# Plain attentions of a four-layer decoder: context per tile of tokens with the row sums in it, in place of normalized probabilities and a context per batch element

## What was changed

The exponentials are turned without being normalized. The values get two columns of ones for each pair of heads (34 columns), so that the context of a tile, now with tokens as rows, comes with its row sums. VectorE inverts the sums and scales the context (128x256), TensorE turns that in two transposes, ScalarE copies it out, and the projection follows, tile by tile. The row sums and the multiplication on GpSimd are gone; GpSimd spreads both parts of the keys for the batch elements after the first, and clears 1088 elements a partition in place of 5120. The value tile is now `VB = sbuf(ctx, "VB", [P, B, NP, VW])` with `VW = 34`.

```diff
-VP = sbuf(ctx, "VP", [P, B, 2, 640])
+VB = sbuf(ctx, "VB", [P, B, NP, VW])
 QT = split(ctx, "QT", [P, 2, B * S])
 E = sbuf(ctx, "E", [P, 4, H * L])
-AT = sbuf(ctx, "AT", [P, 2, NP, S])
-CTS = sbuf(ctx, "CTS", [P, 2, 2, S])
-SM = sbuf(ctx, "SM", [P, 2, 3, H])
+AT = sbuf(ctx, "AT", [P, 2, NP, P])
+CN = sbuf(ctx, "CN", [P, 2, D])
+CTS = sbuf(ctx, "CTS", [P, 2, D])
+SM = sbuf(ctx, "SM", [P, 2, 2, H])
...
 QBANK = (TR[:, 0, :], TR[:, 1, :], CT[:, :], OP[:, :])
 VBANK = (TR[:, 1, :], CT[:, :])
-STEPS = T + 5
+CX = CT[:, 0:NP * VW].rearrange("p (q n) -> p q n", q=NP)
+CONTEXT, SUMS = CX[:, :, 0:32].rearrange("p q (a c) -> p q a c", a=2), CX[:, :, 32:34]
+STEPS = T + 2
...
         def turn(t):
-            pe.wait_ge(normed, t + 1)
+            pe.wait_ge(expd, t + 1)
             if t >= 1:
                 pe.wait_ge(at_out, t)
             for pair in range(NP):
                 last = pe.transpose(TR[:, pair // 4, (pair % 4) * P:(pair % 4 + 1) * P], E[:, t % 4, pair * P:(pair + 1) * P], IDENT[:, :])
             last.then_inc(turned, 1)
 
-        def context(b):
-            pe.wait_ge(at_out, TB * (b + 1))
-            if b == 0:
+        def context(t):
+            pe.wait_ge(at_out, t + 1)
+            if t == 0:
                 pe.wait_ge(v_out, 2 * B)
+                pe.wait_ge(q_lo, 4)
             else:
-                pe.wait_ge(ct_out, b)
-            for j in range(2):
-                for q in range(4):
-                    last = pe.matmul(CT[:, j * S:(j + 1) * S], VP[:, b, j, q * P:(q + 1) * P], AT[:, b % 2, 4 * j + q, :], start=q == 0, stop=q == 3)
+                pe.wait_ge(scaled, t)
+            for pair in range(NP):
+                last = pe.matmul(CX[:, pair, :], AT[:, t % 2, pair, :], VB[:, t // TB, pair, :], start=True, stop=True)
             last.then_inc(ctx_ps, 1)
 
-        def project(b):
-            pe.wait_ge(ct_out, b + 1)
-            if b >= 1:
-                pe.wait_ge(added, TB * b)
-            for t in range(TB * b, TB * (b + 1)):
-                for j in range(2):
-                    last = pe.matmul(OP[:, (t % 2) * D:(t % 2 + 1) * D], CTS[:, b % 2, j, (t % 2) * P:(t % 2 + 1) * P], QO[:, 2 + j, :], start=j == 0, stop=j == 1)
+        def turn_context(t):
+            pe.wait_ge(scaled, t + 1)
+            if t >= 1:
+                pe.wait_ge(added, t)
+            for j in range(KD):
+                last = pe.transpose(OP[:, j * P:(j + 1) * P], CN[:, t % 2, j * P:(j + 1) * P], IDENT[:, :])
+            last.then_inc(ct_turned, 1)
+
+        def project(t):
+            pe.wait_ge(ct_out, t + 1)
+            for j in range(KD):
+                last = pe.matmul(OP[:, D:2 * D], CTS[:, t % 2, j * P:(j + 1) * P], QO[:, 2 + j, :], start=j == 0, stop=j == KD - 1)
             last.then_inc(out_ps, 1)
 
-        for i in range(STEPS):
-            if i < T:
-                score(i)
-            if i >= 4 and i % 2 == 0 and (i - 4) // 2 < B:
-                context((i - 4) // 2)
-            if 2 <= i < T + 2:
-                turn(i - 2)
-            if i >= 5 and i % 2 == 1 and (i - 5) // 2 < B:
-                project((i - 5) // 2)
+        score(0)
+        score(1)
+        for i in range(1, STEPS):
+            if i <= T:
+                turn(i - 1)
+            if i >= 2:
+                turn_context(i - 2)
+            if i + 1 < T:
+                score(i + 1)
+            if i >= 2:
+                project(i - 2)
+            if i <= T:
+                context(i - 1)
...
         for i in range(STEPS):
-            if i >= 4 and i % 2 == 0 and (i - 4) // 2 < B:
-                b = (i - 4) // 2
-                act.wait_ge(ctx_ps, b + 1)
-                if b >= 2:
-                    act.wait_ge(out_ps, b - 1)
-                act.activation(CTS[:, b % 2, :, :].rearrange("p j n -> p (j n)"), CT[:, :], ACT.Copy).then_inc(ct_out, 1)
-            if 2 <= i < T + 2:
-                t = i - 2
-                act.wait_ge(turned, t + 1)
-                if t // TB >= 2:
-                    act.wait_ge(ctx_ps, t // TB - 1)
-                act.activation(AT[:, t // TB % 2, :, (t % TB) * P:(t % TB + 1) * P], TR[:, :, :].rearrange("p a (q n) -> p (a q) n", q=4), ACT.Copy).then_inc(at_out, 1)
             if i < T:
                 act.wait_ge(shifted, i + 1)
                 act.activation(E[:, i % 4, :], E[:, i % 4, :], ACT.Exp, scale=0.25).then_inc(expd, 1)
+            if 1 <= i <= T:
+                t = i - 1
+                act.wait_ge(turned, t + 1)
+                if t >= 2:
+                    act.wait_ge(ctx_ps, t - 1)
+                act.activation(AT[:, t % 2, :, :], TR[:, :, :].rearrange("p a (q n) -> p (a q) n", q=4), ACT.Copy).then_inc(at_out, 1)
+            if 2 <= i:
+                t = i - 2
+                act.wait_ge(ct_turned, t + 1)
+                if t >= 2:
+                    act.wait_ge(out_ps, t - 1)
+                act.activation(CTS[:, t % 2, :], OP[:, 0:D], ACT.Copy).then_inc(ct_out, 1)
 
     @block.gpsimd
     def _(pool):
         pool.wait_ge(w_hi, 1)
         pool.tensor_tensor(CWS[1][:, :], CW[:, :], CWS[0][:, :].bitcast(F32), ALU.subtract).then_inc(w_lo, 1)
-        pool.memset(VP[:, :, :, :].rearrange("p b j n -> p (b j n)"), 0.0).then_inc(v_clear, 1)
+        pool.memset(VB[:, :, :, :].rearrange("p b q n -> p (b q n)"), 0.0).then_inc(v_clear, 1)
+        pool.wait_ge(v_clear, 1)
+        for a in range(2):
+            pool.memset(VB[64 * a:64 * a + 64, :, :, 32 + a:33 + a], 1.0).then_inc(v_clear, 1)
+        pool.wait_ge(v_clear, 3)
         pool.wait_ge(w_hi, 2)
         pool.tensor_tensor(WQ[1][:, :, :], QO[:, 0:2, :], WQ[0][:, :, :].bitcast(F32), ALU.subtract).then_inc(w_lo, 1)
         pool.wait_ge(k_lo, 1)
         for b in range(B):
             for j in range(2):
+                if b > 0:
+                    pool.tensor_tensor(*spread(KB[0][:, b, j, :], KH[:, keys_at(b, j)])).then_inc(kb_hi, 1)
                 pool.tensor_tensor(*spread(KB[1][:, b, j, :], KL[:, keys_at(b, j)])).then_inc(kb_lo, 1)
-        for t in range(T):
-            pool.wait_ge(ssum, 2 * t + 2)
-            pool.tensor_tensor(wide(E[:, t % 4, :]), wide(E[:, t % 4, :]), SM[:, t % 2, 2, :].unsqueeze(2).broadcast_to((P, H, L)), ALU.mult).then_inc(normed, 1)
...
         def shift(t):
             dve.wait_ge(scored, t + 1)
-            if t >= 2:
-                dve.wait_ge(normed, t - 1)
             if t >= 4:
                 dve.wait_ge(turned, t - 3)
             dve.tensor_reduce(SM[:, t % 2, 0, :], wide(scores(t)), AX, ALU.max).then_inc(smax, 1)
             dve.wait_ge(smax, t + 1)
             dve.tensor_tensor(wide(E[:, t % 4, :]), wide(scores(t)), SM[:, t % 2, 0, :].unsqueeze(2).broadcast_to((P, H, L)), ALU.subtract).then_inc(shifted, 1)
 
-        def sums(t):
-            dve.wait_ge(expd, t + 1)
-            dve.tensor_reduce(SM[:, t % 2, 1, :], wide(E[:, t % 4, :]), AX, ALU.add).then_inc(ssum, 1)
-            dve.wait_ge(ssum, 2 * t + 1)
-            dve.reciprocal(SM[:, t % 2, 2, :], SM[:, t % 2, 1, :]).then_inc(ssum, 1)
+        def scale(t):
+            dve.wait_ge(ctx_ps, t + 1)
+            if t >= 2:
+                dve.wait_ge(ct_turned, t - 1)
+            dve.reciprocal(SM[:, t % 2, 1, :].rearrange("p (q a) -> p q a", a=2), SUMS).then_inc(inverse, 1)
+            dve.wait_ge(inverse, t + 1)
+            dve.tensor_tensor(CN[:, t % 2, :].rearrange("p (q a c) -> p q a c", q=NP, a=2), CONTEXT,
+                              SM[:, t % 2, 1, :].rearrange("p (q a) -> p q a", a=2).unsqueeze(3).broadcast_to((P, NP, 2, 16)), ALU.mult).then_inc(scaled, 1)
...
         for i in range(STEPS):
-            if 1 <= i <= T:
-                sums(i - 1)
+            if 2 <= i:
+                scale(i - 2)
             if i < T:
                 shift(i)
-            if i % 2 == 0 and i // 2 + 1 < B:
-                keys(i // 2 + 1)
-            if i >= 6 and i % 2 == 0:
-                add(i - 6)
-                add(i - 5)
+            if 2 <= i:
+                add(i - 2)
```

More of the change, by code:

```diff
@@ L1053, in plain_attend @@
         def plain_attend(tag, gate, CW, QO, MASKH):
+            VW = 34
             with ExitStack() as ctx:
@@ L1078, in plain_attend @@
                 scored = sem(ctx, f"{tag}_scored")
-                smax, shifted, expd, ssum, normed = (sem(ctx, f"{tag}_{s}") for s in ("row_max", "shifted", "exponentials", "row_sums", "probabilities"))
+                smax, shifted, expd = (sem(ctx, f"{tag}_{s}") for s in ("row_max", "shifted", "exponentials"))
                 turned, at_out = sem(ctx, f"{tag}_turned"), sem(ctx, f"{tag}_at_out")
-                ctx_ps, ct_out = sem(ctx, f"{tag}_context_in_psum"), sem(ctx, f"{tag}_context_out")
+                ctx_ps, inverse, scaled = (sem(ctx, f"{tag}_{s}") for s in ("context_in_psum", "sums_inverted", "context_scaled"))
+                ct_turned, ct_out = sem(ctx, f"{tag}_context_turned"), sem(ctx, f"{tag}_context_out")
```

(17 more changed lines are left out.)

## The computation

```python
def _L2_xattn_ref(q, latent_kv, Wq, Wkv_expand, Wout):
    B, S, H, NH, L = (2, 256, 256, 16, 64)
    ...
    qp = q @ Wq.T
    kv = latent_kv @ Wkv_expand.T
    k, v = jnp.split(kv, 2, axis=-1)
    ...
    scores = jnp.einsum('bhqd,bhkd->bhqk', qh, kh) * inv_sqrt_d
    ...
    scores = jnp.where(causal, scores, jnp.finfo(scores.dtype).min)
    attn = jax.nn.softmax(scores, axis=-1)
    out = jnp.einsum('bhqk,bhkd->bhqd', attn, vh)
    out = out.transpose(0, 2, 1, 3).reshape(b, sq, H)
    return out @ Wout.T
...
x = x + jnp.tanh(g_xattn[2]) * _L2_xattn_ref(_layernorm(x, axis=-1), ctx_512, L2_xattn_Wq, L2_xattn_Wkv_expand, L2_xattn_Wout)
```

## Where the time went without the edit

| | us |
|---|---|
| median of 3 runs | 1081.74 (1080.93 to 1086.36) |
| profiled execution, its own time | 1081.09 |
| its span in the trace | 1079.3 |
| TensorE busy in the span | 903.3 (84%) |
| mean of one in layer 3's loop: reciprocal, L1269 | 0.253 |
| gated addition to X, L1273 | 0.455 |
| copy of the context, two tiles, L1211 | 0.599 |
| 8 turns of a tile in a row, L1150 | 1.04 |
| 8 multiplications of a projection in a row, L1170 | 1.89 to 1.99 |
| 16 of a context in a row, L1161 | 3.62 |
| weight load of one of these, L1161 | 0.190 |

### Profiler output for the unedited kernel

The page is one execution under the profiler, slowest core; times in us unless marked ns, Lnnn a source line. Parts: engine busy times, 40 slices in busy tenths (PEclk is TensorE's granted clock), DMA queues, the critical chain, the costliest instruction groups (busy, mean ns, idle before and its releaser), DMA issues. The chain is left out here.

```text
span 1079.3 us, 14057 instructions
## 1 busy us (share of the span) xinstructions
PE 903.3 (84%) x4445; PEld 690.7 (64%) x4445; DVE 611.0 (57%) x1096; ACT 338.7 (31%) x601; POOL 441.9 (41%) x329
## 2 busy tenths in 40 slices
PE   1999999696699999999769959678257879899996
PEld 1888788595566666667559848556145755556664
DVE  5567777557633343443579788686788643222221
ACT  2243443322033333343333323343134331112111
POOL 2477665203168888674402210622272205022222
PEclk9899999796799999999979969699669989899999
DMA  6511110007835544656420010000100077222211
GB/s 230 175 42 51 74 41 1 1 2 274 311 73 86 82 73 80 147 77 179 136 79 1 1 35 1 1 0 1 44 0 1 1 309 285 84 44 40 38 32 10
DMA packets 38287, 84.77 MB, mean 79 GB/s; under 512 B 9693, under 2 KB 27485, under 8 KB 35582
## 3 DMA queue, kind: packets, MB, share of 16 engines
q1 hardware_dynamic: 22046, 64.63, 17.0%
q0 software_dynamic: 16176, 19.31, 10.9%
HBM read 71.23 MB, written 20.68 MB: 85 GB/s over the span
## 5 line engine op out<-in xcount | busy, mean ns | idle before, releaser
L2359 PE MATMUL ffn_GU<-ffn_W,ffn_XTB 128*128 x252 | 91.2, 485 | 1.8 <-DVE ffn_XTB L2268 1.3
L1842 PE MATMUL ffn_GU<-ffn_W,ffn_XTB 128*128 x184 | 85.0, 604 | 0.0
L1662 POOL DMA_INDIRECT out_x<-ffn_YB,ffn_XB x23 | 35.8, 1558 | 118.6 <-DVE ffn_YB L1791 111.9
L2068 POOL DMA_INDIRECT kept_MARKED<-scratch_rows,kept_IDX x63 | 62.7, 995 | 50.2 <-DMA scratch_rows<-ffn_WEIGHT 31.3
L2252 DVE TENSOR_TENSOR ffn_GB<-ffn_GU,ffn_BIAS 128x352 f32<-128x352 f32 x63 | 33.0, 524 | 87.8 <-PE ffn_GU L2359 77.2
L2359 PEld LDWEIGHTS ffn_GU<-ffn_W,ffn_XTB 128*128 128x128 f32 x252 | 43.7, 191 | 34.3 <-issue 20.2
L2390 PE MATMUL ffn_DN<-ffn_W,ffn_HT 96*128 x252 | 64.9, 379 | 0.0
L1869 PE MATMUL ffn_DN<-ffn_W,ffn_HT 128*128 (+1 forms) x248 | 60.6, 389 | 4.1 <-issue 3.3
L1780 DVE COPY ffn_XTB<-ffn_XP 128x256 f32<-128x256 f32 x23 | 9.8, 424 | 87.3 <-PE ffn_XP L1851 87.3
L2108 ACT ACTIVATE ffn_HG<-ffn_GB 128x176 f32<-128x176 f32 x63 | 22.0, 350 | 114.5 <-DVE ffn_GB L2252 64.7
L1842 PEld LDWEIGHTS ffn_GU<-ffn_W,ffn_XTB 128*128 128x128 f32 x184 | 33.1, 189 | 35.9 <-issue 33.3
(11 more groups left out here) (486 smaller groups left out, 2517.4 us busy)
## 6 DMA issues: line engine op xcount, KB each, us to landing
ffn_W<-in_f_w SPq DMA_DIRECT2D x9, 1536.0 KB, 6.7
ffn_W<-in_f_w SPq DMA_DIRECT2D x16, 608.0 KB, 17.9
attn_W<-in_L_pairs SPq DMA_DIRECT2D x8, 1088.0 KB, 5.0
scratch_rows<-in_rows_empty SPq DMA_DIRECT2D x1, 2967.0 KB, 14.8
ffn_XB<-scratch_rows SPq DMA_DIRECT2D x23, 129.0 KB, 2.1
ffn_BIAS<-in_f_bias SPq DMA_DIRECT2D x1, 2816.0 KB, 13.5
kept_STAGE<-in_f_w SPq DMA_DIRECT2D x1, 2048.0 KB, 8.4
kept_STAGE<-in_L_pairs SPq DMA_DIRECT2D x2, 768.0 KB, 6.3
```

The costliest lines, as they stand in the source:

```text
L1662: pool.indirect_dma_start(out[:, :], bass.IndirectOffsetOnAxis(ap=XB[:, i % NB, D:D + 1].bitcast(I32), axis=0), YB[:, i % 3, :], None, bou ...
L1842: last = pe.matmul(GU[:, m, :], x, weights(e, k * 2 * HID3 + m * HID3, HID3), start=k == 0, stop=k == KD - 1)
L2068: pool.indirect_dma_start(XB[:, i % NB, :], None, DR["rows0"][:, :], bass.IndirectOffsetOnAxis(ap=IDX[:, i:i + 1], axis=0)).then_inc(rows_ ...
L2359: last = pe.matmul(GU[:, n % 2, 0:2 * HID], XTB[:, i % 2, k * P:(k + 1) * P], flat[:, bass.ds(e * WIDTH0 + k * 2 * HID, 2 * HID)], start=k ...
```

## Measured

The edit cost 3.8% of the run time.

The kernel takes 1123.79 us (1119.70 to 1127.42) against 1082.05 before: a ratio of 1.038 (95% interval 1.036 to 1.040).

| us | before | after | difference |
|---|---|---|---|
| prologue, layer 2 | 23.25 | 18.71 | -4.5 |
| loop, layer 2 | 54.0 | 79.9 | +25.9 |
| prologue, layer 3 | 23.5 | 18.75 | -4.8 |
| loop, layer 3 | 55.7 | 78.2 | +22.5 |
| all else | | | 0.0 (-3.2 ahead of layer 2, +3.3 behind layer 3) |

What follows compares the result with a forecast made beforehand. VectorE's queue was taken to pace the loop before, a ring of queue orders after. Loop 4.3 us longer less prologue 2.5 made 1.8 for each of two attentions, 3.6 on 1081.74: 1085.5 us, range 1077 to 1094.

Steps and rivals of the forecast that it cites:

- the ring: Attention loop: queue orders on TensorE, ScalarE and VectorE close a cycle, about 7.4 us a turn in place of 4.97.
- its links: Loop: inversion and scaling 0.7, maximum and subtraction 2.4, exponential and copy 2.0, smaller copy 0.35, projection 0.5, context 1.1-1.6, waits 0.2 us.
- projection at 0.5 us: Loop, TensorE: the projection of a tile, waiting for ScalarE's copy, takes 0.5 us of each turn.
- context at 1.1 to 1.6: Loop, TensorE: eight context multiplications take 1.1 to 1.6 us, estimated between eight turns and eight loads of weights.
- its 8.3, 44 and 7.2 us for the loop: Loop: 8.3 us ahead of six turns, 44 us for the turns, 7.2 us for the last two tiles; 60.0 us stated.
- The end of the loop: Loop's last two tiles: 7.2 us, with the shorter chain behind the last tile already included.
- the prologue: Ahead of each loop: VectorE's normalization waits for GpSimd's clearing; clearing 1088 elements starts the queries some 2.5 us earlier.
- VectorE's queue paces the kernel: Loop before the change: VectorE's queue sets the step, with maxima of the third and fourth tile starting 4.97 us apart.
- The other side: Whole kernel: 1076 us if context multiplications run at the turns' pace and the prologue gains 3.4 us; faster, chance 0.13.

## Review

### Why the forecast was wrong in size: the ring was found, its links were undersized

**The main cause.** The change makes a ring of queue orders: the context of a tile is scaled by VectorE ahead of the next maximum and subtraction; ScalarE does the exponential of that subtraction ahead of its two copies; the projection waits for the second copy, and the next context stands behind the projection on TensorE. One turn takes 8.3 to 10.8 us in layer 3, where a step before took 4.97. With the exponential moved to the end of ScalarE's step, and no instruction added or taken away, the kernel took 1067.66 us in place of 1123.79, and TensorE was busy without a pause through steps of 5.22 and 5.67 us. The order alone is therefore worth 56 us, more than the whole loss of 41.7.

**Right: the ring itself, and that the time would rise.** The forecast put the ring at about 7.4 us a turn and the time at 1085.5 us, with chances of 0.44 for the same time and 0.43 for a slower one, so it held the direction only weakly. It named the links above in this order, and gave ScalarE 2.0 us and the maximum with the subtraction 2.4 us. The trace has 1.86 from the exponential's start to the second copy's (0.96 and 0.90), and 2.51 from the maximum's start to the exponential's.

**Failed: projection at 0.5 us and context at 1.1 to 1.6.** These are the two links that TensorE does. The trace has 0.97 us from the projection's start to the context's, and 1.87 to 1.97 for the context at the full clock. The forecast took a record of TensorE for a multiplication of the program, as the table of the profile before also called them. But these multiplications of two binary32 operands have two records each: the projection of a tile, two multiplications in the program, shows as x4, and the eight of a context as x16 (the eight turns of a tile show as x8). With the context at bfloat16 there are 8 records, done in 0.35 to 0.43 us. These two links, 0.5 and 0.3 to 0.8 us short, are why the turn at the full clock is 8.31 us and not 7.4; all others together took 5.43 us where 5.65 were put. The forecast's sums were a little off as well, too little to matter: its links add up to 7.25 to 7.75 us, and its 8.3, 44 and 7.2 us for the loop to 59.5 and not 60.0. The Trainium skill, in "FP8 and Floating Point Precision", section "TensorE Precision Notes", says that true FP32 takes 4 passes through the array. The trace before agrees: the 16 records of a context, 256 columns each, took 3.62 us and began 0.22 apart, and one record of 512 columns in the making of the queries takes 0.23. If that one is a single pass, each of the two records of a multiplication is as long as two passes of 256 columns (an estimate from these two rows).

**Failed: a lower clock was put at nothing.** Six turns of layer 3 took 9.26 us on average, not 8.31. In the stretch before the first context the granted clock was 1.00; in the steps it was 0.50 to 0.91, with TensorE waiting up to 3.3 us in a step for the copy ahead of the projection. With the exponential moved last, at the same work, it was 1.00 through the same six steps. The Trainium skill, in "TensorE: Matmul & The Clock Gate", section "HAM oscillation — how this bites in real kernels", tells of a loop whose waits for transfers make the clock fall again in each pass. The trace agrees, with waits for a copy in place of transfers: 0.91, 0.69, 0.88, 0.72 and 0.83 in steps one after the other. Over six turns the undersized links make some 5.5 us (8.31 for 7.4 each) and the clock 5.7 (9.26 for 8.31).

**Failed: the end of the loop.** The last two tiles were put at 7.2 us, without a working; from the seventh tile's inversion to the last measurement it was 13.7, at a granted clock of 0.50. The clock is only part of it: with the exponential moved last, this stretch still took 10.3 us, its first half at a granted clock of 1.00 and its second at 0.58. So layer 3's loop sums to 8.9 us ahead of the ring, 55.6 of six turns and 13.7, 78.2 in all, where the forecast had 8.3, 44 and 7.2.

**Failed on the low side: the prologue.** The forecast had VectorE's normalization stand still until GpSimd's clearing ends, and the queries begin 2.5 us earlier with a clearing of 1088 elements a partition in place of 5120. The mechanism was right, the size was not: 4.5 and 4.8 us were gained. With the clearing alone put back to 5120 elements the prologues were 23.7 and 23.5 us, as before the change. In layer 2 the stalled normalization went from 6.78 to 3.42 us, by as much as the clearing itself (4.36 to 1.00), and in both layers the queries began 3.2 us earlier. The other 1.4 and 1.6 us were put at nothing: the 24 multiplications that make the queries took 6.9 and 7.2 us before, after a pause of TensorE of 2.1 us, and at a granted clock of 0.79 and 0.76; after the change there was no such pause (0.23 us at the most), and they took 5.5 and 5.6 us at 1.00. With the clearing put back, layer 3's pause was 2.05 us again, and they took 7.0 us at 0.78. The Trainium skill, in "SBUF — State Buffer", section "Who interferes with whom", states that VectorE in a mode that uses both ports and GpSimd lock each other out for a whole instruction. The trace before agrees, and shows more than one instruction: a normalization that elsewhere takes 0.41 us took 6.78 across a subtraction of 2.34 and the clearing of 4.36 that followed it without a gap. It was not so each time: after the change the one of layer 3 stood for the subtraction alone, 2.48 us, and the next took 0.96 beside the clearing.

**Not seen: what else held the step before.** "VectorE's queue paces the kernel" was only part of it. In steps like the one of these rows of the kernel before, VectorE stood idle for 1.12 us, until ScalarE's exponential released its row sums:

```profile
829.71 1.22 DVE L1267 TENSOR_REDUCE attn_SM<-attn_E 128x16 f32<-128x1024 f32 x1 [1.12 <-ACT attn_E L1220]
830.96 0.25 DVE L1269 RECIPROCAL attn_SM<-attn_SM 128x16 f32<-128x16 f32 x1
```

The step was 4.97 us with such an idle time or without it (all but one of the loop): maximum, subtraction, exponential, row sums and reciprocal of one tile follow one another over two engines, a ring too (1.20, 1.26, 1.09, 1.25 and 0.17 us from start to start). And TensorE was busy for 8.00 of 8.00 us in the middle of the loop, so a step could not have become much shorter without taking work off it. This second bound was met in the run with the exponential last: TensorE had no pause in its steps of 5.35 us on average, and they fell to 4.70 when the context was also multiplied at bfloat16.

**The other side** of the forecast, faster at 1076 us if the ring cost less than the prologue gave back, did not come: the prologue gained even more than the 3.4 us which that asked for, but the ring at its shortest, 8.31 us, is well above the 4.97 of a step before.

### What to carry to other kernels

When work is put into queues that run in order, write down for one step what stands ahead of each operation on its engine, and look for a path that comes back to its start one step later: its sum is the step, however idle the engines are. Put an operation that waits long behind those that are ready; here one exchange on ScalarE was worth 56 us. Size the links by records that are matched to the program's instructions, and count what the pauses do to TensorE's clock.

### What the runs showed of the hardware

- Eight multiplications of binary32 operands with only 34 columns took 1.87 us at the full clock and 3.46 at half; at bfloat16 they took 0.35 and 0.43.
- A shorter link frees a ring only down to the next path beside it: 1.5 us less context gave 0.65 us a step at the full clock, since the addition and the measurement then set when the scaling could begin.
- One instruction of VectorE stood still through two of GpSimd in a row, 6.78 us for 0.41 us of work; with a shorter second one it stood through both in one layer (3.42 us) and through the first alone in the other (2.48).
